# Half of a layer norm's scaling moved from GpSimd to VectorE, in the second stage of a transformer block

## The diff under test

For tiles with odd n, VectorE computes (x - mean) * (1 + cb) in one instruction as soon as the mean is there, ScalarE then scales the tile in place by the reciprocal root, and GpSimd only adds sb. Tiles with even n go as before: ScalarE normalises, GpSimd multiplies and adds.

```diff
@@ -943,6 +943,7 @@
         var3_done = sem("var3_done")
         rstd3_done = sem("rstd3_done")
         shift3_done = sem("shift3_done")
+        centred = sem("centred")
         normal3 = sem("normal3")
         scaled3 = sem("scaled3")
         modulated = sem("modulated")
@@ -1004,6 +1005,11 @@
                     nc.scalar.activation(stage[:, n % 2, :, :], oT_ps[n % 2][:], ACT.Copy).then_inc(staged, 1)
 
                 def normalise(n):
+                    if n % 2:
+                        ac.wait_ge(rstd3_done, n // GROUP + 1)
+                        ac.wait_ge(centred, n // 2 + 1)
+                        nc.scalar.activation(hs[:, n % HS, :], hs[:, n % HS, :], ACT.Copy, scale=rstd3[:, n:n + 1]).then_inc(normal3, 1)
+                        return
                     ac.wait_ge(shift3_done, n // GROUP + 1)
                     if n == HS:
                         ac.wait_ge(rows_out[0], 16)
@@ -1057,14 +1063,17 @@
                     nc.gpsimd.tensor_tensor(hs[:, n % HS, :], hs[:, n % HS, :], mod[:, n // ST, CB, :], ALU.mult).then_inc(scaled3, 1)
 
                 def add_shift(n):
-                    pool.wait_ge(scaled3, n + 1)
+                    if n % 2:
+                        pool.wait_ge(normal3, n + 1)
+                    else:
+                        pool.wait_ge(scaled3, n // 2 + 1)
                     nc.gpsimd.tensor_tensor(hs[:, n % HS, :], hs[:, n % HS, :], mod[:, n // ST, SB_, :], ALU.add).then_inc(modulated, 1)
 
                 nc.gpsimd.memset(xb[:], 0.0).then_inc(xb_clear, 1)
                 for g, j, n in rounds():
                     if j == 0 and 0 < g <= NG:
                         power(g - 1)
-                    if 0 <= n - SCALE_LAG < NT:
+                    if 0 <= n - SCALE_LAG < NT and n % 2 == 0:
                         multiply(n - SCALE_LAG)
                     if 0 <= n - SCALE_LAG - 1 < NT:
                         add_shift(n - SCALE_LAG - 1)
@@ -1089,6 +1098,13 @@
                     at = slice(g * GROUP, (g + 1) * GROUP)
                     v.wait_ge(mean3, (g + 1) * GROUP)
                     V.tensor_scalar(var3[:, at], mv3[:, at, 1], EPS, None, ALU.add).then_inc(var3_done, 1)
+
+                def centre(n):
+                    v.wait_ge(mean3, n + 1)
+                    if n == HS + 1:
+                        v.wait_ge(rows_out[0], 16)
+                    V.scalar_tensor_tensor(hs[:, n % HS, :], x1[:, n, :], mv3[:, n, 0:1], mod[:, n // ST, CB, :],
+                                           ALU.subtract, ALU.mult).then_inc(centred, 1)
 
                 def shifts(g):
                     at = slice(g * GROUP, (g + 1) * GROUP)
@@ -1192,6 +1208,8 @@
                         residual(n)
                     if 0 < n <= NT:
                         moments(n - 1)
+                        if n % 2 == 0:
+                            centre(n - 1)
                     if j == 0 and 0 < g <= NG:
                         variances(g - 1)
                     if n < NT:
```

## The computation

```python
x = x + ga * _L0_attn_ref(h, ...)
h = _layernorm(x, axis=-1) * (1 + cb) + sb
x = x + gb * _L0_ffn_ref(h, ...)

def _layernorm(x, axis=-1, eps=1e-05):
    m = jnp.mean(x, axis=axis, keepdims=True)
    v = jnp.var(x, axis=axis, keepdims=True)
    return (x - m) / jnp.sqrt(v + eps)
```

## Where the time went without the edit

| | |
|---|---|
| median of 3 runs | 960.86 us (959.6 to 966.31) |
| the profiled execution's own time | 958.53 us |
| its span in the trace | 956.8 us |
| busy, share of the span | PE 89%, DVE 69%, ACT 63%, POOL 73% |
| mean granted TensorE clock | 0.953 |

### Profiler output for the unedited kernel

The page is one execution under the profiler, slowest core; times in us unless marked ns, Lnnn a source line. Parts: engine busy times, 40 slices in busy tenths (PEclk is TensorE's granted clock), DMA queues, the critical chain, the costliest instruction groups (busy, mean ns, idle before and its releaser), DMA issues. The chain is left out here.

```text
span 956.8 us, 20545 instructions
## 1 busy us (share of the span) xinstructions
PE 849.0 (89%) x8038; PEld 582.3 (61%) x8038; DVE 661.2 (69%) x1254; ACT 606.4 (63%) x1224; POOL 697.2 (73%) x485
## 2 busy tenths in 40 slices
PE   4896999999999999999999878754998999999996
PEld 1352466666666666666666567652667667767675
DVE  3847888888888888888888146862745645645643
ACT  3741678878878778877887846663743643733640
POOL 5207999999999999989999947747575575665452
PEclk9997799999999999999999979955999999999999
DMA  9301000000000000000000044675353353343110
GB/s 277 142 1 34 2 2 2 2 2 3 2 2 2 1 3 2 2 2 2 3 2 2 2 162 147 214 238 174 98 165 103 95 159 119 105 154 108 53 53 20
DMA packets 50018, 63.57 MB, mean 66 GB/s; under 512 B 12207, under 2 KB 43126, under 8 KB 49696
## 3 DMA queue, kind: packets, MB, share of 16 engines
q1 hardware_dynamic: 39202, 45.21, 14.8%
q0 software_dynamic: 8448, 16.81, 5.7%
q10 hardware_dynamic: 2272, 0.24, 0.2%
HBM read 46.66 MB, written 23.09 MB: 73 GB/s over the span
## 5 line engine op out<-in xcount | busy, mean ns | idle before, releaser
L812 POOL TENSOR_TENSOR prob_lo<-prob 128x1024 f16<-128x1024 f32 x224 | 416.2, 1894 | 32.0 <-ACT prob L771 31.8
L830 DVE TENSOR_REDUCE part_max<-x_ps 128x1 f32<-128x512 f32 x512 | 325.2, 682 | 60.2 <-PE x_ps L720 55.1
L771 ACT ACTIVATE prob<-st_ps 128x512 f32<-128x512 f32 x512 | 294.7, 598 | 59.4 <-PE st_ps L708 53.9
L720 PE MATMUL x_ps<-KX,CQ 98*128 98x512 f16 x512 | 204.0, 402 | 5.1 <-DVE part_max L830 2.1
L708 PE MATMUL st_ps<-CQ,KX 99*128 99x512 f16 x512 | 196.6, 385 | 3.8 <-ACT prob L771 2.6
L746 PE MATMUL acc_ps<-VV,prob 128*128 128x65 f16 x1792 | 138.4, 193 | 3.1 <-POOL prob_lo L812 3.1
L746 PE MATMUL acc_ps<-VV,prob_lo 128*128 128x65 f16 x1792 | 138.0, 193 | 0.0
L746 PEld LDWEIGHTS acc_ps<-VV,prob 128*128 128x128 bf16 x1792 | 125.2, 98 | 18.6 <-DVE both L849 5.0
L746 PEld LDWEIGHTS acc_ps<-VV,prob_lo 128*128 128x128 f16 x1792 | 116.9, 97 | 23.0
L1403 ACT ACTIVATE act_f<-g_ps,cols 128x768 f32<-128x768 f32 x64 | 56.9, 900 | 116.5 <-PE g_ps L1535 109.8
L894 POOL DMA_INDIRECT xb<-token_rows,slot_token x48 | 62.3, 1298 | 70.2 <-PE xt_ps L1521 46.3
(11 more groups left out here) (182 smaller groups left out, 1375.1 us busy)
## 6 DMA issues: line engine op xcount, KB each, us to landing
w1f<-in_L_ffn_w SPq DMA_DIRECT2D x8, 1024.0 KB
w2f<-in_L_ffn_w SPq DMA_DIRECT2D x8, 1024.0 KB
x<-in_L_attn_h_t SPq DMA_DIRECT2D x8, 512.0 KB, 9.0
out<-x SPq DMA_DIRECT2D x4, 1024.0 KB, 6.4
tbuf<-x SPq DMA_DIRECT2D x4, 1024.0 KB, 8.6
token_rows<-hs SPq DMA_DIRECT2D x4, 1024.0 KB, 5.3
tbuf<-gb_row SPq DMA_DIRECT2D x4, 1024.0 KB, 4.7
mod<-kept_gates SPq DMA_DIRECT2D x1, 2048.0 KB, 7.0
```

Source lines behind the costliest of these rows:

```text
L720: mm(x_ps[i % 3][:], queries_of[:, n % 2, b * P:(b + 1) * P, j], KX[0:QROWS, n % KRING, f * HALF:(f + 1) * HALF], start=True, stop=True).t ...
L771: nc.scalar.activation(prob[:, k, f * HALF:(f + 1) * HALF], st_ps[i % 2][:], ACT.Exp).then_inc(exp_done, 1)
L812: nc.gpsimd.tensor_tensor(prob_lo[:, k, :], prob[:, k, :], prob_top[:, k, :], ALU.subtract).then_inc(sub_pool, 1)
L830: nc.vector.tensor_reduce(part_max[:, n % 2, j, f:f + 1], x_ps[((n * ST + j) * 2 + f) % 3][:], AX.X, ALU.max).then_inc(smax_done, 1)
```

## Timing with the edit

New time over old: 1.0049, so close to no change.

The changed kernel took 966.04 us (median of 33 runs, 959.07 to 973.95), the kernel before beside it 960.86 us (33 runs, 956.22 to 970.81). The ratio is 1.0049, 95% interval 1.003 to 1.0068: slower by 0.5%, about 4.7 us (0.0049 x 960.86). The two medians are 5.2 us apart; the ratio is taken from the fast runs alone, those within 1.5% of the fastest of their kernel. The span of the profiled execution is 961.0 us, against 956.8 us.

The account below looks back on a forecast made before the run. TensorE was taken to pace the second stage during head projection, with one chain-bound wait per group, and GpSimd nearly to pace the last rounds. +3.2 + 1.5 - 1.7 = +3.0 us, so 963.9 us; range 957 to 970 us.

Parts of the forecast that it names:

- its largest term: Second stage, ahead of the variances: the new VectorE instruction adds 0.45 us a group, +3.2 us in seven groups.
- The term for the chain: New VectorE instruction on each group's last tile, ahead of variances, power, multiply, add and transpose: 0.45 us each, +3.2 us.
- GpSimd's freed time is idle time: Second stage: sixteen multiplies, 11.7 us, leave GpSimd but not the chain's one, so the freed time is mostly idle.
- The +1.5 us for VectorE and GpSimd holding each other up, and for little idle time where routing runs: The other eight new instructions, run while GpSimd works, are held up and hold GpSimd up; VectorE has little slack in routing.
- the second reason: Part of the +1.5 us: VectorE has 20 us idle before the residual in all, but little where routing runs.
- The -1.7 us at the end: Last rounds, GpSimd nearly setting the pace: three fewer multiplies free 2.2 us, 1.7 us expected, as ScalarE soon binds.
- its two cost terms: The +3.2 us for the instruction ahead of the variances and the +1.5 us for hold-ups and little idle time in routing.
- its gain: The -1.7 us expected in the last rounds from three fewer GpSimd multiplies.

## Afterwards

### Why the prediction was right, and what it had wrong inside

The forecast was 963.9 us, 3 us more than before and within 1%; measured was a ratio of 1.0049 (1.003 to 1.0068), 966.04 us against 960.86 us. The direction, the range and the mechanism of its largest term held; about half of the cost came otherwise.

**The main cause, shown in the groups without routing.** The stage runs in groups of four tiles, and its time is the distance from one group's variances to the next's. VectorE's new instruction for a group's last tile stands ahead of the variances, and variances, power, one multiply, one add and TensorE's transpose follow each other. In the groups without routing (the second and third distances) it lengthened a group from 8.20 us to 8.61 us and TensorE's wait from 1.24 us to 1.64 us. With only the tiles n % 4 = 3 moved to VectorE these groups took the same 8.61 us, with only the tiles n % 4 = 1 they took 8.20 us. With the last tile's instruction and its moments moved ahead of the residual, into time in which VectorE waited for TensorE, they took 7.99 us (0.21 us of the gain goes with the moments) and the whole kernel 960.5 us (ratio 1.0003, 0.9977 to 1.0028). Three more such instructions in front of the variances of the kernel before made a group 1.19 us longer and the kernel 1.5% slower.

It is not the whole cost. With only the tiles n % 4 = 3 moved the kernel took 962.48 us (1.0026, 1.0004 to 1.0047), with only the tiles n % 4 = 1, none of which stands in the chain, 963.47 us (1.0028, 1.0001 to 1.0055): the two halves cost the same.

**The term for the chain: right in a group, smaller in the sum.** Forecast were 0.45 us a group and 3.2 us in seven; measured were 0.40 us a group, and 2.2 us in seven with only the tiles n % 4 = 3 moved (59.61 us where it was 57.43 us). With both halves the seven groups of the changed kernel's first trace grew by 2.8 us without what the half clock added (0.37 + 0.40 + 0.40 + 0.40 + 0.70 + 0.11 + 0.42). The last three of these are groups with routing, and the fifth and seventh, like the fourth (8.85 us), stayed at 10.60 and 9.97 us when the last tile's instruction was moved ahead of the residual. So the place in the chain alone does not explain their growth; VectorE's load in routing (below) is the likely rest.

**GpSimd's freed time is idle time: right.** Without VectorE's new instruction, and with the sixteen multiplies gone (a kernel that leaves the centring and 1 + cb out for odd tiles), the groups without routing stayed at 8.20 and 8.21 us, the stage gained 1.0 us and the time 0.2%, with an interval that includes none (0.9955 to 1.0004).

**The +1.5 us for VectorE and GpSimd holding each other up, and for little idle time where routing runs: the size near, the hold-up not shown to cost anything.** The hold-up is real, one new instruction took 1.01 us for 0.48 us while GpSimd was adding, but in the groups without routing it cost nothing. Where routing runs the second reason bears out: in the kernel before VectorE was idle for only about 0.14 us each of the fifth distance (9.90 us) and of the seventh (9.56 us), and either half of the change made these 0.24 to 0.30 us longer. The half with tiles n % 4 = 1 lengthened the stage by 1.8 us in its one trace, part of it at half clock. How much of the rest is VectorE's load and how much is contention wasn't separated.

**The -1.7 us at the end: too large.** Measured -0.63 us behind the last variances. Forecast was that 1.7 us of three multiplies' 2.2 us would come back in the last rounds. It took GpSimd for the engine that sets the pace there and expected ScalarE to bind soon; it bound nearly at once. GpSimd's waits for ScalarE's normalise rose from 0.36 us to 1.04 us, and two tiles still took 3.14 us (transposes at 630.66 and 633.80 us), as before (624.92 and 628.05 us: 3.13 us).

**The term that was missing: TensorE's clock.** In two traces of the changed kernel the granted clock fell to half (1.2 GHz of 2.4 GHz) inside the stage, for a little over 3 us each time; in two traces of the kernel before it stayed full from the second group to the last residual. The third group took 8.61 us at full clock and 10.25 us with such a stretch; the fourth took 10.51 us with one, and 8.85 us at full clock with only the tiles n % 4 = 3 moved: 1.65 us each. The fifth, in which VectorE does the routing, lost nothing by it: 10.60 us with a half-clock stretch and 10.60 us without. The seventh lost 0.28 us. In the first trace the sum is 2.8 + 1.66 - 0.63 = 3.8 us (83.81 less 79.98), in the second 2.8 + 3.3 + 0.28 - 0.63, 5.7 us; the 4.7 us of the 33 runs lie between. The clocks listed for the runs point the same way: the median over the whole program is 0.947 in the changed kernel and 0.950 to 0.951 before. By these it is an estimate that 6 to 8 us more ran at half clock (0.003 to 0.004 x 2 x 960 us), about two such stretches. That the forecast of 3 us came near 4.7 us is in part luck: its two cost terms, 4.7 us together, were 1.9 us above the 2.8 us at full clock, its gain was 1.1 us too large, and the clock's 1.7 to 3.6 us were missing.

What brings the falls stays open. Every one of the ten in this stage, over six traces with such an instruction on VectorE, began at the end of a TensorE wait of 1.56 us or more or within 1.3 us behind it, and none came behind the 1.24 us of before. But with only the tiles n % 4 = 1 moved, which left the waits of the groups without routing at 1.24 us, the median clock was 0.948, lower than the 0.9505 with only the tiles n % 4 = 3 moved.

The Trainium skill ("TensorE: Matmul & The Clock Gate", Part 1) says that a gate sets TensorE's clock by how busy the engine has lately been, and that the moment of a switch varies from run to run. The traces agree with the second: the same kernel's first fall came at 592.0 us in one trace and at 583.0 us in the other. With the first they agree in so far as every fall came with a wait; what decides it no run here shows.

### What to carry to other kernels

Taking work from an engine that waits in the chain gave next to nothing here (1.0 us for sixteen multiplies of 0.73 us); what counts is where the new work lands in the receiving engine's order. Before adding an instruction to an engine with idle time, look up which instruction behind it the others are waiting for, and put the new one into the idle time ahead of the last input, not between that input and the signal. Look, too, whether that idle time is there in every round: in the fourth, fifth and seventh groups, where routing runs, the move gained nothing. Where TensorE has regular waits, leave room in the forecast for more than their lengthening: here the changed kernel, with 0.4 us more in a group, ran stretches at half clock that cost up to 1.65 us each.

### What the runs showed of the hardware that was not expected

TensorE's clock halved in the middle of a stage in which it was about 80% busy (4.05 of 5 us in 585 to 590 us), after waits of 1.64 us, in both traces of the changed kernel, and once after a wait of 1.56 us with only the tiles n % 4 = 1 moved. In the kernel before, with waits of at most 1.24 us up to 619 us, it did not; that the length of the wait alone decides is not shown. A wait of 1.64 us does not always bring it: the first trace has such waits ending at 582.09 and 590.69 us, and only the second is followed by a fall.

A VectorE instruction with two tensors in SBUF and a GpSimd instruction slow each other down: 1.01 us for 0.48 us, and 1.60 us for 1.41 us on GpSimd's side. The Trainium skill ("GPSIMD Engine Reference", Key points) names this, contention with VectorE instructions that have two SBUF inputs, and the trace agrees. What no row here shows is a price for it on the critical path: in the groups without routing all that was held up had time, and in those with routing it wasn't told apart from VectorE's load.
